# Two LSTM recurrences: the low half of h from one VectorE scan over interleaved operands

### Which function is being tuned?

```python
def _lstm(xWb, U, reverse=False, return_sequences=False):
    ...
    def step(carry, xw):
        h, c = carry
        z = xw + h @ U
        i, f, g, o = jnp.split(z, 4, axis=-1)
        i = jax.nn.sigmoid(i)
        f = jax.nn.sigmoid(f)
        g = jnp.tanh(g)
        o = jax.nn.sigmoid(o)
        c = f * c + i * g
        h = o * jnp.tanh(c)
        return ((h, c), h)
...
h_fwd = _lstm(x @ Wf + bf, Uf, reverse=False)
h_bwd = _lstm(x @ Wb + bb, Ub, reverse=True)
latent = jnp.concatenate([h_fwd, h_bwd], axis=-1)
rep = jnp.broadcast_to(latent[:, None, :], (x.shape[0], x.shape[1], 2 * H))
dec = _lstm(rep @ Wd + bd, Ud, return_sequences=True)
return dec @ Wo + bo
...
h = jnp.concatenate([h, _L0_txt_ref(x_txt, L0_txt_shared_embedding, L0_txt_hash_weights_table)], axis=1)
h = h + _L0_attn_ref(_layernorm(h, axis=-1), L0_attn_Wf, L0_attn_Uf, L0_attn_bf, L0_attn_Wb, L0_attn_Ub, L0_attn_bb, L0_attn_Wd, L0_attn_Ud, L0_attn_bd, L0_attn_Wo, L0_attn_bo)
h = h + _L0_ffn_ref(_layernorm(h, axis=-1), ...)
```

### What was edited?

In both recurrences the full h and the subtraction go, and one `tensor_tensor_scan` makes hb. A scan computes state = multiplier x state - subtrahend, element by element. The operands of each batch entry stand as three neighbours: multipliers (0, tc, osc), subtrahends (-1, 0, ha), so that the state is 1, then tc, then osc x tc - ha = hb; every third output is hb. tc, osc and ha become strided thirds of these tiles. The decoder still writes the full h, behind the scan. On TensorE the ha matmuls of the o gate move behind the hb matmuls of the other three. Some memsets at the start of the program are new.

```diff
--- before.py
+++ after.py
@@ -159,14 +159,21 @@
         Wdl = sb("Wdl", [128, 2 * 512], F16)
         G = [sb(f"G{d}", [128, 2, 5, B]) for d in range(2)]
         prod = [sb(f"prod{d}", [128, 2, B]) for d in range(2)]
-        osc = [sb(f"osc{d}", [128, B]) for d in range(2)]
-        tc = [sb(f"tc{d}", [128, B]) for d in range(2)]
-        H = [sb(f"H{d}", [128, B]) for d in range(2)]
-        ha = [sb(f"ha{d}", [128, B], F16) for d in range(2)]
-        hb = [sb(f"hb{d}", [128, B], F16) for d in range(2)]
+        scan_mul = [sb(f"scan_mul{d}", [128, 3 * B]) for d in range(2)]
+        scan_sub = [sb(f"scan_sub{d}", [128, 3 * B], F16) for d in range(2)]
+        scan_out = [sb(f"scan_out{d}", [128, 3 * B], F16) for d in range(2)]
+
+        def third(tile, k):
+            return tile[:, :].rearrange("p (b k) -> p b k", k=3)[:, :, k]
+
+        tc = [third(scan_mul[d], 1) for d in range(2)]
+        osc = [third(scan_mul[d], 2) for d in range(2)]
+        ha = [third(scan_sub[d], 2) for d in range(2)]
+        hb = [third(scan_out[d], 2) for d in range(2)]
         zc = sb("zc", [128, 32])
         zcs = [sb(f"zcs{p}", [128, 32], F16) for p in range(2)]
         hist = sb("hist", [128, CC])
+        first_h = sb("first_h", [128, B])
         sq = sb("sq", [D, CC])
         cen = sb("cen", [D, CC])
         var, var_nh, rstd, rt, ru, three_half = [sb(n, [128, 1]) for n in ("var", "var_nh", "rstd", "rt", "ru", "three_half")]
@@ -285,15 +292,18 @@
             for d in range(2):
                 pool.memset(G[d][:, :, 0:4, :], 0.0).then_inc(L["gates"][d], 1)
                 pool.memset(G[d][:, :, 4, :], 0.0).then_inc(L["ogate"][d], 1)
-                pool.memset(ha[d][:, :], 0.0).then_inc(L["ha"][d], 1)
-                pool.memset(hb[d][:, :], 0.0).then_inc(L["hb"][d], 1)
+                pool.memset(scan_mul[d][:, :], 0.0).then_inc(S["memset"], 1)
+                for k, value in enumerate((-1.0, 0.0)):
+                    pool.memset(third(scan_sub[d], k), value).then_inc(S["memset"], 1)
+                pool.memset(ha[d], 0.0).then_inc(L["ha"][d], 1)
+                pool.memset(scan_out[d][:, :], 0.0).then_inc(L["hb"][d], 1)
             pool.memset(three_half[:, :], 1.5).then_inc(S["memset"], 1)
             pool.memset(t_three[:, :], 1.5).then_inc(S["memset"], 1)
             pool.memset(ones16[:, :], 1.0).then_inc(S["memset"], 1)
-            pool.wait_ge(S["memset"], 3)
+            pool.wait_ge(S["memset"], 9)
             pool.memset(xn[64:65, :], 1.0).then_inc(S["memset"], 1)
             pool.memset(XC[DOWN, :], X_SCALE).then_inc(S["memset"], 1)
-            pool.wait_ge(S["memset"], 5)
+            pool.wait_ge(S["memset"], 11)
 
 
             done = [0]
@@ -643,18 +653,19 @@
 
                 def high(g):
                     for part in (Ua, Ul):
-                        mm(z(g, d), U(part, net, g), ha[d][:, :], start=False)
+                        mm(z(g, d), U(part, net, g), ha[d], start=False)
 
                 def low(g):
-                    return mm(z(g, d), U(Ua, net, g), hb[d][:, :], start=False)
+                    return mm(z(g, d), U(Ua, net, g), hb[d], start=False)
 
                 pe.wait_ge(L["ha"][d], t + 1)
-                for g in range(4):
+                for g in range(3):
                     high(g)
                 pe.wait_ge(L["hb"][d], t + 1)
                 for g in range(3):
                     last = low(g)
                 last.then_inc(L["zgfi"][d], 1)
+                high(3)
                 low(3).then_inc(L["zo"][d], 1)
 
             def enc_body(c, ahead, extra=None):
...
@@ -697,6 +708,7 @@
             def mlp(u, k):
 
                 if u == 1:
+                    pe.wait_ge(L["hfull"][0], CH_T * k + CH_T)
                     mm(p_t[0:D, 0:CC], A("Wo"), hist[:, :]).then_inc(S["f_mm"], 1)
                 elif u == 2:
                     pe.wait_ge(S["h2"], k + 1)
@@ -875,7 +887,7 @@
                 act.wait_ge(L["zo"][d], t + 1)
                 act.activation(G[d][:, par, 4, :], o_bank[d][:, 0:B], ACT.Tanh, scale=Z_ACT).then_inc(L["ogate"][d], 1)
                 act.wait_ge(L["cell"][d], t + 1)
-                act.activation(tc[d][:, :], G[d][:, 1 - par, 0, :], ACT.Tanh, scale=0.5).then_inc(L["tanhc"][d], 1)
+                act.activation(tc[d], G[d][:, 1 - par, 0, :], ACT.Tanh, scale=0.5).then_inc(L["tanhc"][d], 1)
 
             def enc_body(c, extra=None):
                 for u in range(CH_T):
@@ -1127,36 +1139,36 @@
             def scaled_o(d, t, par):
 
                 v.wait_ge(L["ogate"][d], t + 2)
-                v.tensor_scalar(osc[d][:, :], G[d][:, par, 4, :], 1.0, 0.5 * H_SCALE, ALU.add,
+                v.tensor_scalar(osc[d], G[d][:, par, 4, :], 1.0, 0.5 * H_SCALE, ALU.add,
                                 ALU.mult).then_inc(L["osc"][d], 1)
 
-            def state_high(d, t, h_out):
+            def state_high(d, t):
 
                 v.wait_ge(L["tanhc"][d], t + 1)
                 v.wait_ge(L["osc"][d], t + 1)
-                v.tensor_tensor(ha[d][:, :], osc[d][:, :], tc[d][:, :], ALU.mult).then_inc(L["ha"][d], 1)
-                v.tensor_tensor(h_out, osc[d][:, :], tc[d][:, :], ALU.mult).then_inc(L["hfull"][d], 1)
-
-            def state_low(d, t, h_out):
-
-                v.wait_ge(L["hfull"][d], t + 1)
-                v.tensor_tensor(hb[d][:, :], h_out, ha[d][:, :], ALU.subtract).then_inc(L["hb"][d], 1)
+                v.tensor_tensor(ha[d], osc[d], tc[d], ALU.mult).then_inc(L["ha"][d], 1)
+
+            def state_low(d, t):
+
+                v.wait_ge(L["ha"][d], t + 2)
+                v.tensor_tensor_scan(scan_out[d][:, :], scan_mul[d][:, :], scan_sub[d][:, :], 0.0, ALU.mult,
+                                     ALU.subtract).then_inc(L["hb"][d], 1)
 
             def enc_body(c, ahead, extra=None):
 
                 for u in range(CH_T):
                     t, par = c * CH_T + u, u % 2
-                    state_high(0, t, H[0][:, :])
+                    state_high(0, t)
                     products(1, t, par)
-                    state_low(0, t, H[0][:, :])
+                    state_low(0, t)
                     cell(1, t, par)
                     scaled_o(1, t, par)
                     if extra is not None:
                         extra(u)
-                    state_high(1, t, H[1][:, :])
+                    state_high(1, t)
                     if ahead or u < CH_T - 1:
                         products(0, c * CH_T + (u + 1), 1 - par)
-                    state_low(1, t, H[1][:, :])
+                    state_low(1, t)
                     if ahead or u < CH_T - 1:
                         cell(0, c * CH_T + (u + 1), 1 - par)
                         scaled_o(0, c * CH_T + (u + 1), 1 - par)
...
@@ -1224,16 +1236,17 @@
             def dec_body(k, behind, extra=None):
                 for u in range(CH_T):
 
-                    t, h_out = k * CH_T + (T + u), H[0][:, :] if u == 0 else hist[:, u * B:u * B + B]
+                    t, h_out = k * CH_T + (T + u), first_h[:, :] if u == 0 else hist[:, u * B:u * B + B]
                     products(0, t, u % 2)
                     cell(0, t, u % 2)
                     scaled_o(0, t, u % 2)
-                    state_high(0, t, h_out)
-                    state_low(0, t, h_out)
+                    state_high(0, t)
+                    state_low(0, t)
+                    v.tensor_tensor(h_out, osc[0], tc[0], ALU.mult).then_inc(L["hfull"][0], 1)
                     if behind:
                         mlp(u, k - 1)
                     if u == 1:
-                        v.tensor_copy(hist[:, 0:B], H[0][:, :]).then_inc(S["first_h"], 1)
+                        v.tensor_copy(hist[:, 0:B], first_h[:, :]).then_inc(S["first_h"], 1)
                     if extra is not None:
                         extra(u)
 
```

More of the change, by code:

```diff
@@ L672, in _ @@
             pe.wait_ge(S["weights"], WEIGHTS)
-            pe.wait_ge(S["memset"], 5)
+            pe.wait_ge(S["memset"], 11)
             pe.wait_ge(S["x_img"], 1)
@@ L691, in _ @@
                     for part, state in ((Wda, ha), (Wdl, ha), (Wda, hb)):
-                        last = mm(p_t[:, 8 * g:8 * g + 8], part[:, c], state[d][:, :],
+                        last = mm(p_t[:, 8 * g:8 * g + 8], part[:, c], state[d],
                                   start=(g == 0 and d == 0 and part is Wda and state is ha))
@@ L1177, in _ @@
             v.memset(G[0][:, 0, 0, :], 0.0).then_inc(S["zc"], 1)
-            v.memset(ha[0][:, :], 0.0).then_inc(S["zc"], 1)
-            v.memset(hb[0][:, :], 0.0).then_inc(S["zc"], 1)
+            v.memset(ha[0], 0.0).then_inc(S["zc"], 1)
+            v.memset(hb[0], 0.0).then_inc(S["zc"], 1)
             v.wait_ge(S["zc"], 4)
```

### What did one profiled run look like?

How to read it: one execution, slowest core, us unless ns; L and a number is a source line. 1 busy time by engine, 2 the same in 40 slices (tenths; PEclk the granted TensorE clock), 3 DMA queues, 4 the chain that set the end, 5 groups by cost and what they waited for, 6 DMA issues and landing times.

```text
span 792.2 us, 32768 instructions
## 1 busy us (share of the span) xinstructions
PE 635.1 (80%) x11908; PEld 548.0 (69%) x11908; DVE 530.7 (67%) x3787; ACT 355.3 (45%) x1986; POOL 107.8 (14%) x275
## 2 busy tenths in 40 slices
PE   4989947899999999999999757677767766777763
PEld 3777736799999999999998645555555555555552
DVE  3677687777777777777777656556656665665564
ACT  3876643455555555555555423333333333333330
POOL 7789230000000000000000001101110111011101
PEclk9999975555555555555555555555555555555555
DMA  8431000000000000000000000000000000000000
GB/s 327 131 115 53 0 1 3 3 4 2 0 0 0 0 0 0 0 0 0 0 0 2 3 2 1 1 0 0 0 0 0 0 0 0 0 0 0 1 1 21
DMA packets 7143, 13.28 MB, mean 17 GB/s; under 512 B 2429, under 2 KB 2429, under 8 KB 6974
## 3 DMA queue, kind: packets, MB, share of 16 engines
q1 hardware_dynamic: 5534, 12.00, 4.5%
q0 software_dynamic: 768, 0.53, 0.3%
q10 hardware_dynamic: 800, 0.20, 0.1%
HBM read 12.33 MB, written 0.39 MB: 16 GB/s over the span
## 4 chain that ended last, share of the span: by engine, by line
issue 81%; PE 8%; POOL 4%; DVE 4%; DMA 1%; POOLq 1%; ACT 1%; SPq 0%; DVEq 0%; ACTq 0%
PE p_b L456 2%; PE zA L456 2%; POOL rt L444 2%; PE zB L456 1%; DMA ca<-packa 1%; POOL ru L444 1%; PE p_x L467 1%; POOL rstd L444 1%; DVE ctxb L973 1%; DVE cmask L965 1%; DVE ctxv L970 1%; POOLq L443 1%; DVE beats L1247 0%; PE p_a L467 0%; PE p_t L509 0%
## 5 line engine op out<-in xcount | busy, mean ns | idle before, releaser
L878 ACT ACTIVATE tc<-G 128x8 f32<-128x8 f32 x576 | 120.1, 209 | 218.2 <-DVE G L1124 218.2
L1137 DVE TENSOR_TENSOR ha<-osc,tc 128x8 f16<-128x8 f32 x576 | 96.3, 167 | 111.4 <-ACT tc L878 111.0
L456 PE MATMUL zA<-ha,Ua 128*128 128x8 f16 x1152 | 113.2, 174 | 55.6 <-DVE ha L1137 49.1
L1118 DVE SCALAR_TENSOR_TENSOR prod<-G 128x16 f32<-128x16 f32 x576 | 100.7, 175 | 77.7 <-ACT G L873 75.6
L456 PEld LDWEIGHTS zA<-ha,Ua 128*128 128x128 f16 x1152 | 80.9, 104 | 91.0 <-DVE ha L1137 83.0
L873 ACT ACTIVATE G<-zA 128x24 f32<-128x24 f32 x384 | 72.9, 190 | 135.8 <-PE zA L456 133.4
L456 PE MATMUL zA<-ha,Ul 128*128 128x8 f16 x1152 | 105.7, 168 | 0.0
L1124 DVE SCALAR_TENSOR_TENSOR G<-prod 128x8 f32<-128x8 f32 x576 | 96.2, 167 | 6.6
L1130 DVE TENSOR_SCALAR osc<-G 128x8 f32<-128x8 f32 x576 | 94.4, 164 | 0.0
L456 PE MATMUL zA<-hb,Ua 128*128 128x8 f16 x1152 | 92.7, 175 | 0.5
L444 POOL TENSOR_TENSOR rt<-rstd 128x1 f32<-128x1 f32 x36 | 6.9, 193 | 631.2 <-DVE rstd L1199 629.3
(11 more groups left out here) (253 smaller groups left out, 1983.6 us busy)
## 6 DMA issues: line engine op xcount, KB each, us to landing
X<-x SPq DMA_DIRECT2D x8, 1024.0 KB, 5.7
ca<-packa SPq DMA_DIRECT2D x1, 2514.5 KB, 15.8
ca<-packa SPq DMA_DIRECT2D x1, 649.0 KB, 7.6
emb<-table,hidx POOLq DMA_INDIRECT x16, 3.2
out<-fin SPq DMA_DIRECT2D x2, 96.0 KB, 1.8
out<-fin ACTq DMA_DIRECT2D x2, 96.0 KB, 1.9
cb<-packb SPq DMA_DIRECT2D x1, 163.0 KB
hwt<-hashw,widx POOLq DMA_INDIRECT x8, 3.0
```

The source lines that it names most:

```text
L456: return pe.matmul(o, l, r, start=start, stop=stop, skip_group_check=True)
L878: act.activation(tc[d][:, :], G[d][:, 1 - par, 0, :], ACT.Tanh, scale=0.5).then_inc(L["tanhc"][d], 1)
L1118: v.scalar_tensor_tensor(prod[d][:, :, :], G[d][:, par, 2:4, :], 1.0, G[d][:, par, 0:2, :], ALU.add, ALU.mult).then_inc(L["prod"][d], 1)
L1137: v.tensor_tensor(ha[d][:, :], osc[d][:, :], tc[d][:, :], ALU.mult).then_inc(L["ha"][d], 1)
```

### How fast was the old version?

| | before |
|---|---|
| time, median of 3 runs | 794.75 us (794.42 to 795.66) |
| profiled execution, its own time | 793.97 us |
| span in the profile | 792.2 us |
| TensorE busy | 635.1 us, 80% |
| VectorE busy | 530.7 us, 67% |
| ScalarE busy | 355.3 us, 45% |
| GpSimd busy | 107.8 us, 14% |

### Faster or slower?

The edit hardly moved the run time (+0.5%).

The changed kernel takes 799.02 us (median; the kernel before, beside it, 794.42 us), a ratio of 1.005 (95% interval 1.0026 to 1.0075). The span of the profiled execution is 794.8 us, against 792.2.

What follows compares the result with a forecast made beforehand. Both recurrences were taken as bound by latency, not by a full engine. Encoder +13 us and decoder -7 us summed to +6 us, giving 800 us, range 785 to 814.

Steps and rivals of the forecast that it cites:

- the encoder at +13 us: Encoder: longer scan less the earlier start, (0.045 - 0.01) us in each of 384 half steps, +13 us.
- the decoder at -7: Decoder: scan 0.045 us longer but 0.08 us earlier, -0.035 us a step over 192 steps, -7 us.
- Two recurrences with different limits: Encoder: VectorE's order ties both directions, 0.83 us between low halves, ha outside; decoder: low half waits for full h.
- The scan's duration: Both recurrences: the scan over 24 elements takes 0.21 us, 0.045 more than the subtraction; 183 ns at least.
- The rival of the prediction: Scan takes only 0.183 us; encoder pays 3 us, decoder gains 12, time 786 us; chance of faster 0.29.
- The price in the encoder: Encoder: the longer operation costs 0.045 us in each of 384 half steps.
- What the removed wait gives in the encoder: Encoder: the earlier start gains only about 0.01 us a half step, which the full h adds to the loop.
- What it gives in the decoder: Decoder: without the wait for full h, the scan starts about 0.19 us behind ha, not 0.27: 0.08 earlier.
- The o gate: TensorE: the gate moved behind the other three has slack, since its tanh runs second; no time given.

### Why was the prediction right, and where its terms were off?

The main cause of the 4.6 us that the kernel lost: in the encoder the scan over 24 elements (204 ns) is longer than the subtraction over 8 (165 ns), and that length stands in a loop that runs through both directions, paid once in each of 384 half steps, while the wait that it removes was hardly on that loop. With the scan cut to 8 elements alone the encoder took 325.4 us instead of 336.8 (the kernel 781.76 us instead of 799.02). With the subtraction put back in the encoder alone the kernel took 792.31 us. In the decoder the wait was on the path, and there the change won 4.0 us.

The mechanism was forecast; that the time came so near (800 us against 799.02) is in part luck. The prediction had the encoder at +13 us, where it lost 9.2, and the decoder at -7, where it won 4.0; the two errors, about 4 and 3 us, cancel.

- **Two recurrences with different limits.** The prediction took the encoder as tied by VectorE's order (one low half, its gates, their products, then the other direction's low half) and the decoder as a plain chain. Right: the encoder lost 9.2 us and the decoder won 4.0. With the scan issued ahead of the products the encoder took 41 us more than after the change (the kernel 840.72 us), though the scan started earlier; had each direction run at its own pace, it would have gained.
- **The scan's duration.** Forecast 0.21 us, measured 204 ns, 39 above the subtraction. Cut to 8 elements the scan took 169 ns in the encoder, and a subtraction on the same strided tiles 172, so the start is no dearer there; in the decoder, with no such subtraction beside it, it took 178, where the subtraction on dense tiles took 167. The elements are dearer: 16 more cost 32 ns, 2 ns each, where the same VectorE operation over 16 and over 8 elements (products and cell) took 175 and 167 ns before and 176 and 166 after, 1.0 to 1.25 ns each. The Trainium skill ("DVE: opcode table, instruction layouts, handler registers and perf-mode slots", section 6, Datapath and trigger behaviour) says that the built-in scan runs at half throughput; this trace agrees, with 1.6 to 2 times the price of an element. The rival of the prediction, a scan of 0.183 us and 786 us in all, needed about 1 ns for each element and falls by this.
- **The price in the encoder.** Forecast 0.045 us a half step, 17 us. Measured: 11.4 us for the length (0.030 each) and 2.4 us for the form on strided tiles (325.4 us with the scan over 8 elements, against 323.0 with a subtraction over 8 elements on dense tiles that waits for ha alone), 13.8 us in all. The prediction did not name the strided tiles. With the full h and the subtraction kept on them the encoder still took 2.9 us more than before, and the subtraction 172 ns instead of 165, which is 2.7 us over 384 half steps; the moved o gate alone took nothing (327.4 against 327.6 us). That the tiles are the cause is by exclusion and by these 7 ns; no run changed them alone.
- **What the removed wait gives in the encoder.** Forecast 0.01 us a half step, 4 us; measured 4.6 us, together with a subtraction that was 3 ns shorter in that kernel.
- **What it gives in the decoder.** Forecast 0.08 us a step, 15 us; measured 11.1 us, 0.058 a step, on dense tiles with a subtraction over 8 elements that waits for ha alone. The start itself did move as forecast: on the mean hb started 0.28 us behind ha before and 0.20 in that kernel (0.21 with the scan). What the prediction left out is TensorE, which stands next on the path. Its eight ha matmuls were through before hb came in the kernel before; with hb earlier the first hb matmul queued behind the last of them, 0.26 us behind hb instead of 0.23, and the gates' tanh stood 0.52 us behind hb instead of 0.50. That is about 0.02 of the 0.08 us. The price was over-sized too: 0.031 for the length and 0.006 for the form, 7.1 us, where 0.045 and 9 us were forecast. The two errors cancel in part: -4.0 us where -7 was forecast.
- **The o gate** behind the others has slack: with its matmuls put back alone, 799.87 us against 799.02. With the scan over 24 elements the low half comes late enough for all eight ha matmuls to be done ahead of it. Where it comes earlier, the order matters: with eight of them ahead the first hb matmul queued (0.03 us behind the last of them), and with six ahead and the scan cut to 8 elements it did not (0.06 us). What this is worth in time was not measured by itself.

The sum by the runs, before to after: the wait removed -4.6 and -11.1, strided tiles and the scan's form +2.4 and +1.2, its length +11.4 and +5.9, together +5.2 us. These steps lead from one kernel to the next, so they add up to the +5.1 between the marks of before and after by construction, but for rounding; the check from outside is the +4.6 of the medians. The forecast was +6. The smallest parts, the 1.2 us above all, also hold the moved gate, whose matmuls leave hb's way in that same step, and are single profiles.

### What carries over to other kernels?

In a recurrence bound by latency, an operation that saves an instruction is priced by its own duration on the chain: two short operations, one of them hidden, can beat one that is 40 ns longer. An operand that comes earlier is worth only what the next engine can take: look when that engine is done with the work queued ahead of it (here 0.02 of 0.08 us were lost so). Where two chains share an in-order engine, find which loop closes through that order first; an earlier release in front of an instruction that waits for the other chain gives little, here about 0.01 of the 0.08 us. A scan used for a trick on interleaved operands pays for every padding element, here 2 ns each.

### What did the runs show that was not expected?

Strided tiles have a price at 8 elements: ha 174 ns instead of 167, the subtraction 172 instead of 165, the tanh of the cell 213 instead of 209. In the encoder they are what is left to explain 2.4 to 2.9 us.

The image stage does not always take the same time with the same code. The encoder's first products stood at 114.75 us in the profile of the kernel with the o gate moved alone, at 120.1 in that of after, and between 122.3 and 122.5 in the six others. That spread is larger than the effect under study, so the stages were compared between their own marks. It also accounts for the low times of these two executions: 785.99 us with the o gate moved alone is 7.6 below that kernel's median, with an image stage 7.7 us shorter, and 796.75 us of after is 2.3 below its median, with one 2.3 us shorter. What decides it is open.
